# Final block of a gated attention and expert kernel: later gathers for the completed groups, and a loop on TensorE

**Profile.** How to read it: one execution, slowest core, us unless ns; L and a number is a source line. 1 busy time by engine, 2 the same in 40 slices (tenths; PEclk the granted TensorE clock), 3 DMA queues, 4 the chain that set the end, 5 groups by cost and what they waited for, 6 DMA issues and landing times. The chain is left out here.

```text
span 2010.8 us, 40479 instructions
## 1 busy us (share of the span) xinstructions
PE 1920.7 (96%) x12469; PEld 1494.6 (74%) x12470; DVE 1110.7 (55%) x1765; ACT 784.5 (39%) x1557; POOL 1225.4 (61%) x1383
## 2 busy tenths in 40 slices
PE   6799999999999999999999999999879999999799
PEld 5587877878787787878778787786658766666587
DVE  4556565656556566565656656565447533333287
ACT  3244454444545444454444445454432122222000
POOL 2377677776867777677777767675522533332463
PEclk9899999999999999999999999999889999999899
DMA  6754848466483755738375483746135454444787
GB/s 220 199 142 126 228 108 221 120 172 179 127 240 97 197 149 144 209 114 234 104 188 153 134 242 97 214 126 198 50 129 199 144 170 146 146 146 131 199 246 212
DMA packets 171275, 331.82 MB, mean 165 GB/s; under 512 B 20295, under 2 KB 69447, under 8 KB 170583
## 3 DMA queue, kind: packets, MB, share of 16 engines
q1 hardware_dynamic: 154316, 285.79, 49.9%
q0 software_dynamic: 10800, 33.30, 6.1%
q10 hardware_dynamic: 6112, 12.13, 1.8%
HBM read 214.83 MB, written 115.80 MB: 164 GB/s over the span
## 5 line engine op out<-in xcount | busy, mean ns | idle before, releaser
L940 DVE TENSOR_REDUCE neg_max<-score 112x1 f32<-112x750 f32 x512 | 480.7, 939 | 553.6 <-PE score L1246 552.1
L646 ACT ACTIVATE probs_t<-st 125x448 f32<-125x448 f32 x768 | 413.8, 541 | 501.9 <-PE st L1272 499.0
L515 POOL TENSOR_TENSOR acc<-acc,probs_t 125x448 f32<-125x448 f32 x256 | 310.4, 1212 | 53.9 <-ACT probs_t L646 52.7
L1272 PE MATMUL st<-q_stack,k_stack 98*125 98x224 f32 x1536 | 330.4, 297 | 3.1 <-DMA q_stack<-shift_rows 1.8
L1210 PE MATMUL proj<-ctx_hi,weights 128*128 128x376 f32 (+1 forms) x1024 | 329.2, 347 | 0.0
L517 POOL TENSOR_TENSOR acc<-acc,probs_t 125x448 f32<-125x448 f32 x256 | 295.0, 1152 | 20.1
L1272 PEld LDWEIGHTS st<-q_stack,k_stack 98*125 98x125 f32 x1536 | 266.4, 189 | 54.7 <-issue 24.9
L1246 PE MATMUL score<-k_stack,q_stack 96*112 96x512 f32 (+1 forms) x1024 | 283.5, 358 | 16.9 <-DMA k_stack<-k_parts 8.7
L1220 PE MATMUL proj<-weights,ctx_hi 128*125 128x512 f32 x768 | 248.8, 405 | 5.0 <-issue 5.0
L507 POOL TENSOR_TENSOR acc<-probs_t 125x448 f32<-125x448 f32 x128 | 145.7, 1140 | 163.8 <-PE pv L1323 145.5
L1246 PEld LDWEIGHTS score<-k_stack,q_stack 96*112 96x112 f32 x1024 | 160.1, 178 | 70.3 <-issue 46.7
(11 more groups left out here) (238 smaller groups left out, 2759.5 us busy)
## 6 DMA issues: line engine op xcount, KB each, us to landing
k_stack<-k_parts SPq DMA_DIRECT2D x192, 375.0 KB, 6.3
ctx_raw<-in_ctx_t SPq DMA_DIRECT2D x64, 375.0 KB, 9.9
k_parts<-k_hi SPq DMA_DIRECT2D x64, 375.0 KB, 6.8
k_parts<-k_lo SPq DMA_DIRECT2D x64, 375.0 KB, 7.4
y_slots<-y_sb SPq DMA_DIRECT2D x71, 256.0 KB, 3.0
q_stack<-q_parts SPq DMA_DIRECT2D x64, 224.0 KB, 6.0
gu_sb<-in_w_gu ACTq DMA_DIRECT2D x4, 2048.0 KB, 15.1
x_in<-in_x SPq DMA_DIRECT2D x16, 448.0 KB, 9.2
```

The lines of the kernel that those rows point to most:

```text
L515: nc.gpsimd.tensor_tensor(both, both, tiles(c, p, pair, 0), ALU.add).then_inc(half_added, 1)
L646: act.activation(probs_t[0:KW, (c * PHASES + p) % 2, u % HC, :], st[u % 2][0:KW, 0:2 * L], ACT.Exp)\
L940: nc.vector.tensor_reduce(neg_max[:, h // HC % 2, h % HC, t:t + 1], score[0:QW, 0:S], axis=AX.X, op=ALU.max, negate=True).then_inc(maxed, 1)
L1272: ins = nc.tensor.matmul(st[u % 2][0:KW, k * L:(k + 1) * L], k_stack[0:SHIFTED, h, kt * KW:(kt + 1) * KW], q_stack[0:SHIFTED, h, :], start ...
```

**Old kernel.**

- median of 3 runs: 2016.85 us (2014.12 to 2017.68)
- profiled execution: 2012.53 us, span 2010.8 us
- TensorE busy: 1920.7 us (96%)
- VectorE, ScalarE, GpSimd busy: 55%, 39%, 61%
- DMA: 331.82 MB, mean 165 GB/s

**Reference program.**

```python
x = x + tanh(g_xattn[0]) * attention(layernorm(x), ctx, ...)      # 16 x 224 tokens, 512 wide
flat = layernorm(x)                                               # 3584 x 512
shared = sum over 2 experts: (silu(flat @ wg_s) * (flat @ wu_s)) @ wd_s
weights, indices = top_k(softmax(flat @ router_w), 2)             # 16 routed experts
routed = sum over the 2 picked: weight * ((silu(flat @ wg_r) * (flat @ wu_r)) @ wd_r)
out = x + tanh(g_ffn[0]) * (shared + routed)
```

**Change tried.** In the final block, the load of the second completed group's sums moves from the start to the beginning of the turn s = 1, and the gathers for the completed groups are issued for group 0 in turn 0, groups 1 and 2 in turn 1, and group 3 in turn 2, where they were groups 0 and 1 in turn 0, group 2 in turn 1 and group 3 in turn 2. TensorE's four written-out groups become a loop of four turns.

```diff
             sp.wait_ge(total_stored, 16 * GT * (HEAD - FIRST_IN_BLOCK))
-            for l in range(RING):
-                load_light(l)
+            load_light(0)
             for s in range(HEAVY):
+                if s == 1:
+                    load_light(1)
                 stored = range(s - 1, s) if s < HEAVY - 1 else range(s - 1, HEAD)
...
-                for l in range(RING) if s == 0 else range(RING + s - 1, min(RING + s, HEAD)):
+                for l in ((0,), (1, 2), (3,), ())[s]:
                     if l >= RING:
                         pool.wait_ge(light_done, l - RING + 1)
                         take_waits(6)
...
         def _(pe):
-            for g in range(HEAVY):
+            with pe.Fori(0, HEAVY) as g:
                 for j in range(SC):
```

**Predicted.** TensorE was taken as the bound in groups one to three of the final block, with transfers hidden behind it. The sum was 2016.85 - 11 (first group) + 1 (loop), about 2007 us, 8 times in 10 between 1999 and 2015.

**Effect.** The kernel needs nearly the same time, 0.22% less.

The kernel after the change takes 2013.68 us (median of 16 runs, 2003.84 to 2017.59), the kernel before 2015.89 us (16 runs beside them). The ratio is 0.9978 with a 95% interval of 0.9968 to 0.9989: faster by 0.22%, some 4.4 us by the ratio (the two medians differ by 2.2 us), where 2007 us had been forecast.

A forecast was written before the change was run, and what follows sets the result against it.

The forecast's parts named there:

- Group 0 is about 16 us too long, and fewer gathers shorten it by 10 to 12 us: TensorE's first group in the final block: 47.3 us, about 16.6 too long; 16 gathers for 24 save 10 to 12 us.
- The gaps are programs that arrive late behind a full DMA: TensorE's gaps, 1884.0 to 1902.4 us: programs arrive late behind the burst of gathers, at DMA share 0.94.
- What moves into group 1 is mostly hidden: Group one gains 2.75 MB, 10 us of transfers; VectorE may wait a few microseconds, mostly hidden by some 7 us of slack.
- the first step: First group of the final block: the burst ends about 10 us sooner, saving 10 to 12 us.
- The loop costs 1 us: TensorE's loop over the final block's groups adds turns at 0.3 us at most each: 1 us.
- a loop whose body is fetched again at each turn: Final block: three 6 us fetch stalls against 11 saved, about 2024 us; slower by over 0.2% was given 0.12.

**Why the prediction was too fast.**

The main cause of the outcome: a long run of closely spaced gathers stalls TensorE, ScalarE and VectorE together, and the change shortens one such run and makes another. In TensorE's first group of four (group 0) the run falls from 24 gathers to 16, and the group gains 9.2 us in the trace (47.3 to 38.1 us). In the next turn 16 gathers follow each other instead of 8, and group 1 gives 4.5 us back (35.2 for 30.7). The difference is near the 4.4 us of the ratio. With the later gathers and the later load alone, and no loop, the ratio was 0.9974 and group 1 gave 4.8 us back. (The load was not moved alone; but the bytes of the gathers themselves, moved by plain loads, left no gap.) With the gathers for the completed groups left out, no gap was left and the ratio was 0.9897.

Group 2 took 5.7 us longer in that trace (36.4 for 30.7), and this loss is less settled. The gathers around it are issued in the same turns in both kernels. With the loop alone and all gathers as before, group 2 was 2.2 us longer in one trace; with the later gathers alone it was 1.5 us longer, without a gap. So the moved gathers are not shown to cause this part, and it may come and go between executions.

- **Group 0 is about 16 us too long, and fewer gathers shorten it by 10 to 12 us.** Held nearly: 47.3 us became 38.1. The gaps end when the gathers do: the last gather of the first turn starts at 1888.90 instead of 1897.30, and TensorE's last gap ends at 1892.38 instead of 1902.32. Without those gathers the group took 30.9 us, so the size of the loss was read rightly too.
- **The gaps are programs that arrive late behind a full DMA.** Wrong. In the kernels with the loop, queue q8 carries 24 instruction packets instead of 27, so q8 brings TensorE's program. In the kernel before it moved no packet between 1870 and 1906 us: TensorE came back to full pace at 1902.32 without one, so it was not one that it had been waiting for. Nor do packets and gaps go together later. The DMA view of 1905 to 1975 has this for the kernel before, which has no gap there:

```profile
q8 instruction: 3, 0.05, 0.3%
q14 instruction: 2, 0.02, 0.1%
```

  and this for the kernel after, whose groups 1 and 2 do have gaps:

```profile
q10 hardware_dynamic: 1056, 0.92, 5.6%
q14 instruction: 2, 0.02, 0.1%
```

  TensorE fetched nothing there and stalled all the same. Nor is it a full DMA: with the bytes of those gathers moved by plain loads the DMA share in group 0 was 1.04, and the group took 30.9 us.
- **What moves into group 1 is mostly hidden.** This is the step that failed and cost the forecast. It priced the moved transfers as bytes: some waiting of VectorE, with slack behind it. But moved gathers bring the gaps with them: 16 in a row made group 1 longer by 4.5 us, and by 4.8 us with the loop left out. The sum had 11 us gained and almost nothing lost, 10 us in all; by the ratio 4.4 us were gained. That 2013.68 us lies inside the stated 1999 to 2015, and that the time fell by a little over the 0.2% named there, bears out only the first step.
- **The loop costs 1 us.** Its term was small and could have been nought: the loop alone gave 1.0000 (0.9985 to 1.0014). The rival named in the prediction, a loop whose body is fetched again at each turn, fell with the missing q8 packets: in the kernel after q8 moved none from 1900 us to the end. The Trainium skill (page "Runtime: NRT & Kernel Launch", section "Instruction fetch mechanics") says that a taken branch whose target is outside the pages held at that moment forces a fetch and a stall; it also gives TensorE room for 2,048 instructions. The trace agrees with the second, in that a turn of 288 matmuls and weight loads was repeated without a fetch; no run here shows the first.

The kernel after ran from 2003.84 to 2017.59 us; without the gathers for the completed groups four runs lay within 1989.35 to 1993.75. That the length of the gaps differs from run to run would fit this (group 2 took 36.4 us in one trace with the later gathers and 32.2 in another), but with one trace for each kernel it is not shown.

Open is what the stalled engines share, and whether the indexed form of the gathers or the scattered rows that they read makes a run of them harmful; the plain loads differed in both. Open too is when a run becomes harmful: 24 gathers 1.25 us apart left 10.4 us of gaps in group 0 of the kernel before, 16 gathers 1.3 us apart left 2.4 us in group 1 of the kernel after, but 20 gathers 1.40 us apart left none in group 2 of the kernel before.

**What to carry to other kernels.**

When an engine trickles without a semaphore to wait for, do not stop at "its program is late" or "the DMA is full": look whether its instruction queue carried packets at all in that stretch, and replace the suspected transfers by plain ones of the same size. Count a long run of gathers as a possible cost to the compute engines, and when some are moved, add up the run that they join: a delay moved from one turn to the next is not hidden merely because the next turn has DMA share to spare. Pauses between gathers removed the stall here (0.5 us of gaps for 10.4) and gained no time (ratio 1.0020), because the rows then came late.

**What was not expected of the hardware.**

- A run of gathers holds up three engines and releases them together. In the kernel before TensorE, VectorE and ScalarE go on at 1902.32, 1902.41 and 1902.47, within a microsecond of the last packets of the gathers (the last lie before 1902). VectorE's inputs had been ready since 1886.07, and those of the silu that ScalarE then began since 1883.81. ScalarE was late first: the gate product of its third silu was done at 1878.93, and the silu started at 1885.53, when TensorE's gaps were only beginning. ScalarE's timeline there:

```profile
1885.53 0.54 ACT L2615 ACTIVATE silu_s<-gate_bank 128x448 f32<-128x448 f32 x1 [10.90 <-remote]
1902.47 0.55 ACT L2615 ACTIVATE silu_s<-gate_bank 128x448 f32<-128x448 f32 x1 [16.40 <-remote]
```

- The granted clock falls once TensorE has begun to trickle: in the kernel before it was 1.00 until the gaps, 0.62 over the 18.4 us of them, a mean between TensorE's levels of 2.4 and 1.2 GHz, and still 0.50 (1.2 GHz) in 1902.3 to 1905.4, after the last gap. The group's 145 matmuls were busy for 36.8 us there and for 30.9 us without the gathers.
- Plain loads in the same queue that GpSimd fills, at 101.9% of 16 engines in 1884 to 1896, left TensorE busy for 12.00 of 12.00 us.
